# Last MoE layer: all 17 down products of a supertile in three split passes, five of the low halves made on GpSimd

### What does this kernel compute?

```python
scores = sigmoid(h @ gate_w.T)                  # 32 experts, grouped top-8 routing -> combine[t, e]
g = silu(einsum('th,eih->tei', h, w_gate))      # I = 64
u = einsum('th,eih->tei', h, w_up)
routed = einsum('tei,ehi->th', g * u * combine[:, :, None], w_down)
shared = silu(h @ sh_gate.T) * (h @ sh_up.T) @ sh_down.T
x = x + routed + shared
```

### What does the change do?

Every down product now reads split operands. The weights `Dn` go; `Dh` and `Dl` cover all 17. ScalarE makes the high half of every `t_s`. The low halves of the first five steps of each supertile (steps 2 to 6 in supertile 0) are made on GpSimd under a semaphore of their own, the others on VectorE. `t_h` and `t_l` have five buffers instead of four. GpSimd issues its gathers in steps 0 to 3 instead of 0, 2, 4, 6 and combines in steps 5 and 6 instead of 8 and 9. `pairs` and `rep` share their memory.

```diff
@@ -89,7 +89,7 @@
 
 LAG2, RB2, CB2, TB2 = 5, 4, 11, 8
 FAST, GROWN = 3, (8, 10)
-SPLIT, HB2, HALVES = 2, 4, range(5, 17)
+SPLIT, HB2 = 2, 5
 BEHIND, EARLY = 8, 5
 SC = 4
 BG = 2
@@ -134,12 +134,16 @@
 
 def halved_at():
 
-    steps, k = {}, 0
+    steps = {}
     for n, some in weighted_at().items():
-        here = [m for m in some if m % NC2 in HALVES and 1 <= m // NC2 < NS - 1]
-        steps[n + SPLIT] = [(m, k + i) for i, m in enumerate(here)]
-        k += len(here)
+        steps[n + SPLIT] = list(some)
     return steps
+
+
+def lows_by(pool):
+
+    first = {m for m in range(NS * NC2) if (2 <= m <= 6 if m < NC2 else m % NC2 < 5)}
+    return [m for m in range(NS * NC2) if (m in first) == pool]
 
 
 class Chain:
...
@@ -313,8 +319,7 @@
         t_h, t_l = (a(n, [P, HB2, ST], F32R) for n in ("t_h", "t_l"))
         Gh, Gl = (a(n, [P, NC2, P], F32R) for n in ("Gh", "Gl"))
         Uh, Ul = (a(n, [P, NC2, P], F32R) for n in ("Uh", "Ul"))
-        Dn = a("Dn", [P, NC2, P])
-        Dh, Dl = (a(n, [P, len(HALVES), P], F32R) for n in ("Dh", "Dl"))
+        Dh, Dl = (a(n, [P, NC2, P], F32R) for n in ("Dh", "Dl"))
 
         with ExitStack() as st:
             b = allocator(st)
...
@@ -379,21 +384,14 @@
         def f2_dst(g):
 
             if g < NG - 1:
-                hi, lo = ((Gh, Gl), (Uh, Ul), (Dn, None))[g // 4]
+                hi, lo = ((Gh, Gl), (Uh, Ul), (Dh, Dl))[g // 4]
                 c = g % 4 * 4
-                return [(hi[:, c:c + 4, :], lo[:, c:c + 4, :] if lo is not None else None, slice(0, 4))]
-            return [(hi[:, NP2:NC2, :], lo[:, NP2:NC2, :] if lo is not None else None, slice(n, n + 1))
-                    for n, (hi, lo) in enumerate(((Gh, Gl), (Uh, Ul), (Dn, None)))]
+                return [(hi[:, c:c + 4, :], lo[:, c:c + 4, :], slice(0, 4))]
+            return [(hi[:, NP2:NC2, :], lo[:, NP2:NC2, :], slice(n, n + 1))
+                    for n, (hi, lo) in enumerate(((Gh, Gl), (Uh, Ul), (Dh, Dl)))]
 
         def f2_bank(g):
             return bank[FB2[g]][:, :].rearrange("p (a b) -> p a b", a=4)
-
-        def f2_high_low(g):
-
-            if 9 <= g <= 11:
-                at = slice((g - 9) * 4, (g - 8) * 4)
-                return Dh[:, at, :], Dl[:, at, :]
-            return f2_dst(g)[0][:2]
 
         def f2_raw(g):
             return raw[:, g % RAWS, :].rearrange("p (a b) -> p a b", a=4)
@@ -729,15 +727,27 @@
             for h in range(2):
                 combine(1, h)
             rstd(1)
+            halved, by_pool = halved_at(), lows_by(True)
+
+            def low_t(m):
+                pool.wait_ge(F["th"], m + 1)
+                if m >= HB2:
+                    pool.wait_ge(F["dn"], m - HB2 + 1)
+                pool.tensor_tensor(t_l[:, m % HB2, :], t_s[:, m % TB2, :], t_h[:, m % HB2, :].bitcast(F32), ALU.subtract)\
+                    .then_inc(F["tlp"], 1)
+
             for i in range(NS):
                 for p in range(NC2):
                     for name, j in steps_at(i, p):
                         if name == "prstd":
                             rstd(j)
-                    if i + 2 < NS and p % 2 == 0 and p < 8:
-                        gather(i + 2, p // 2)
-                    if i + 2 < NS and p in (8, 9):
-                        combine(i + 2, p - 8)
+                    if i + 2 < NS and p < TPS:
+                        gather(i + 2, p)
+                    if i + 2 < NS and p in (5, 6):
+                        combine(i + 2, p - 5)
+                    for m in halved.get(i * NC2 + p, ()):
+                        if m in by_pool:
+                            low_t(m)
 
 
         @block.scalar
@@ -874,8 +884,6 @@
             def turned_high(g):
 
                 act.wait_ge(s_f2ps, g + 1)
-                if 9 <= g <= 11:
-                    copy(f2_high_low(g)[0], f2_bank(g))
                 for hi, lo, part in f2_dst(g):
                     ins = copy(hi, f2_bank(g)[:, part, :])
                 ins.then_inc(s_f2h, 1)
@@ -982,13 +990,12 @@
 
             halved = halved_at()
 
-            def high_t(m, k):
+            def high_t(m):
                 act.wait_ge(F["t"], m + 1)
-                if k >= HB2:
-                    act.wait_ge(F["dn"], halves[k - HB2] + 1)
-                copy(t_h[:, k % HB2, :], t_s[:, m % TB2, :]).then_inc(F["th"], 1)
-
-            halves = [m for some in halved.values() for m, _ in some]
+                if m >= HB2:
+                    act.wait_ge(F["dn"], m - HB2 + 1)
+                copy(t_h[:, m % HB2, :], t_s[:, m % TB2, :]).then_inc(F["th"], 1)
+
             silu(0)
             y_tokens(NBK - 1)
             for n in range(1, EARLY):
@@ -1009,10 +1016,13 @@
                             prep_sc(j)
                         if name == "cT":
                             prep_c(j)
-                    for m, k in halved.get(n, ()):
-                        high_t(m, k)
+                    for m in halved.get(n, ()):
+                        high_t(m)
                     if n >= EARLY:
                         silu(n)
+            for n in range(NS * NC2, NS * NC2 + SPLIT):
+                for m in halved.get(n, ()):
+                    high_t(m)
             acc_out(NS - 1)
 
 
@@ -1275,15 +1285,9 @@
             def turned_low(g):
 
                 dve.wait_ge(s_f2h, g + 1)
-                if g < 8 or 9 <= g <= 11:
-                    high, low = f2_high_low(g)
-                    tt(low, f2_bank(g), high.bitcast(F32), ALU.subtract).then_inc(s_f2l, 1)
-                if g == 8:
-                    dve.memset(spare[:, :], 0.0).then_inc(s_f2l, 1)
-                if g == NG - 1:
-                    for hi, lo, part in f2_dst(g)[:2]:
-                        ins = tt(lo, f2_bank(g)[:, part, :], hi.bitcast(F32), ALU.subtract)
-                    ins.then_inc(s_f2l, 1)
+                for hi, lo, part in f2_dst(g):
+                    ins = tt(lo, f2_bank(g)[:, part, :], hi.bitcast(F32), ALU.subtract)
+                ins.then_inc(s_f2l, 1)
 
             def sorted_low(b):
                 dve.wait_ge(B["xh"], b + 1)
@@ -1504,15 +1508,14 @@
             for n in range(3):
                 gated(n)
 
-            def low_t(m, k):
-                dve.wait_ge(F["th"], k + 1)
-                if k >= HB2:
-                    dve.wait_ge(F["dn"], halves[k - HB2] + 1)
-                tt(t_l[:, k % HB2, :], t_s[:, m % TB2, :], t_h[:, k % HB2, :].bitcast(F32), ALU.subtract)\
+            def low_t(m):
+                dve.wait_ge(F["th"], m + 1)
+                if m >= HB2:
+                    dve.wait_ge(F["dn"], m - HB2 + 1)
+                tt(t_l[:, m % HB2, :], t_s[:, m % TB2, :], t_h[:, m % HB2, :].bitcast(F32), ALU.subtract)\
                     .then_inc(F["tl"], 1)
 
-            steps, halved = weighted_at(), halved_at()
-            halves = [m for some in halved.values() for m, _ in some]
+            steps, halved, by_dve = weighted_at(), halved_at(), lows_by(False)
             for i in range(NS):
                 for p in range(NC2):
                     n = i * NC2 + p
@@ -1530,10 +1533,14 @@
                     for name, j in here:
                         if i >= 1 and name.startswith("rt_"):
                             prep[name](j)
-                    for m, k in halved.get(n, ()):
-                        low_t(m, k)
+                    for m in halved.get(n, ()):
+                        if m in by_dve:
+                            low_t(m)
                     if i >= 1 and p == SLOTS["x2"]:
                         residual(i - 1)
+            for n in range(NS * NC2, NS * NC2 + SPLIT):
+                for m in halved.get(n, ()):
+                    low_t(m)
             residual(NS - 1)
 
 
@@ -1855,7 +1862,7 @@
                     ins = transpose(bank[7][:, t * P:(t + 1) * P], yT[:, b % 2, t * P:(t + 1) * P])
                 ins.then_inc(B["yt_ps"], 1)
 
-            halves = [m for some in halved_at().values() for m, _ in some]
+            by_dve, by_pool = lows_by(False), lows_by(True)
 
             def weights_of(p):
                 return NP2 if p == 0 else p - 1
@@ -1924,19 +1931,15 @@
 
             def down_product(n):
                 j, p = n // NC2, n % NC2
-                pe.wait_ge(F["t"], n + 1)
+                if n in by_pool:
+                    pe.wait_ge(F["tlp"], by_pool.index(n) + 1)
+                else:
+                    pe.wait_ge(F["tl"], by_dve.index(n) + 1)
                 if p == 0 and j >= 1:
                     pe.wait_ge(F["accS"], j)
-                if n in halves:
-                    k = halves.index(n)
-                    pe.wait_ge(F["tl"], k + 1)
-                    w = p - HALVES[0]
-                    ins = three(bank[6][:, :], Dh[:, w, :], Dl[:, w, :], t_h[:, k % HB2, :],
-                                t_l[:, k % HB2, :], start=False, stop=(p == NC2 - 1))
-                else:
-                    ins = mm(bank[6][:, :], Dn[:, weights_of(p), :], t_s[:, n % TB2, :], start=(p == 0),
```

(13 more changed lines are left out.)

### What does the profiler show before the change?

One profiled execution on the slowest core, in us unless ns is written; L12 is line 12 of the kernel. 1 busy time (PEld: TensorE's weight loads), 2 busy tenths in 40 slices (PEclk: granted clock), 3 DMA queues, 4 the chain that ended last, 5 costly groups with the idle time before them and its releaser, 6 DMA issues.

```text
span 672.1 us, 11547 instructions
## 1 busy us (share of the span) xinstructions
PE 623.0 (93%) x3354; PEld 465.6 (69%) x3354; DVE 538.6 (80%) x1357; ACT 422.4 (63%) x779; POOL 345.7 (51%) x410
## 2 busy tenths in 40 slices
PE   7887898888869999989999999999999999999997
PEld 7664565555658888868777656776777767677873
DVE  4687799998975666876775787999999999989973
ACT  3584678765468998878985434664737466473530
POOL 5134758778776567856467672653808255000000
PEclk9687779889779999999999999999999999999999
DMA  8999014012344555654328544544536354444561
GB/s 201 305 384 272 18 32 119 29 32 64 98 133 123 175 162 169 178 152 144 114 67 200 126 96 101 153 114 131 140 100 171 95 148 123 131 109 125 146 157 32
DMA packets 77836, 90.20 MB, mean 134 GB/s; under 512 B 15361, under 2 KB 44011, under 8 KB 77774
## 3 DMA queue, kind: packets, MB, share of 16 engines
q1 hardware_dynamic: 72648, 80.96, 43.7%
q0 software_dynamic: 4288, 8.40, 4.6%
q10 hardware_dynamic: 838, 0.11, 0.1%
HBM read 64.48 MB, written 24.90 MB: 133 GB/s over the span
## 4 chain that ended last, share of the span: by engine, by line
PE 57%; DVE 12%; POOL 10%; issue 6%; ACT 2%; DMA 1%; DVEq 0%; ACTq 0%; POOLq 0%
PE bank L1644 9%; PE bank L1646 9%; PE bank L1645 9%; PE pair_banks L1937 7%; PE pair_banks L1546 4%; PE score_banks L1644 4%; POOL x_sorted L619 4%; PE score_banks L1646 4%; PE score_banks L1645 4%; PE pair_banks L1644 2%; PE pair_banks L1646 2%; PE pair_banks L1645 2%; POOL yg L694 2%; DMA yg<-y_sorted,posi 1%; POOL sm L603 1%
## 5 line engine op out<-in xcount | busy, mean ns | idle before, releaser
L981 ACT ACTIVATE r_s<-bank 128x512 f32<-128x512 f32 x136 | 80.7, 595 | 67.4 <-PE bank L1646 64.1
L1452 DVE TENSOR_TENSOR t_s<-rc_s,bcb 128x512 f32<-128x512 f32 x128 | 89.0, 698 | 4.8 <-PE pair_banks L1937 4.8
L619 POOL DMA_INDIRECT x_sorted<-xsb,posi x64 | 63.8, 997 | 31.0 <-DVE xsb L1248 16.2
L694 POOL DMA_INDIRECT yg<-y_sorted,posi x64 | 68.6, 1071 | 18.1 <-issue 17.6
L1439 DVE TENSOR_TENSOR rc_s<-r_s,score_banks 128x512 f32<-128x512 f32 x90 | 61.1, 679 | 17.8 <-ACT r_s L981 14.3
L1644 PE MATMUL bank<-fxh,Gh 128*128 128x512 f32 x136 | 73.2, 538 | 0.0
L746 ACT ACTIVATE t_h<-t_s 128x512 fp32r<-128x512 f32 x72 | 45.3, 629 | 42.1 <-DVE t_s L1452 27.5
L1937 PE MATMUL pair_banks<-t_s,Dn 128*128 128x512 f32 x128 | 63.1, 591 | 0.0
L1511 DVE TENSOR_TENSOR t_l<-t_s,t_h 128x512 fp32r<-128x512 f32 x72 | 53.7, 745 | 0.2
L1646 PE MATMUL bank<-fxh,Gl 128*128 128x512 f32 x136 | 53.7, 395 | 0.0
L1645 PE MATMUL bank<-fxl,Gh 128*128 128x512 f32 x136 | 53.4, 392 | 0.0
(11 more groups left out here) (335 smaller groups left out, 1833.2 us busy)
## 6 DMA issues: line engine op xcount, KB each, us to landing
bcb<-c_rows SPq DMA_DIRECT2D x128, 256.0 KB, 4.1
wraw<-in_L_xattn_W SPq DMA_DIRECT2D x46, 256.0 KB, 3.0
x_sorted<-wraw SPq DMA_DIRECT2D x1, 5888.0 KB, 18.8
y_sorted<-wraw SPq DMA_DIRECT2D x1, 5888.0 KB, 33.7
xg<-x_sorted SPq DMA_DIRECT2D x23, 256.0 KB, 2.7
y_sorted<-ysb SPq DMA_DIRECT2D x23, 256.0 KB, 2.0
ctxb<-in_ctx SPq DMA_DIRECT2D x8, 256.0 KB, 5.5
out<-x_all SPq DMA_DIRECT2D x8, 256.0 KB, 4.3
```

The lines of the kernel that those rows point to most:

```text
L619: pool.indirect_dma_start(out=xs, out_offset=bass.IndirectOffsetOnAxis(ap=posi[:, m, c:c + 1], axis=0), in_=xsb[:, m % SC, :], in_offset=N ...
L694: pool.indirect_dma_start(out=yg[:, j % 2, t, c, :], out_offset=None, in_=ys, in_offset=bass.IndirectOffsetOnAxis(ap=posi[:, j * TPS + t, ...
L981: act.activation(r_s[:, n % RB2, :], bank[n % 3][:, :], ACT.Silu).then_inc(F["act"], 1)
L1452: tt(t_s[:, n % TB2, :], rc_s[:, n % CB2, :], bcb[:, p - 1, :], ALU.mult).then_inc(F["t"], 1)
```

### How fast was the old version?

| | |
|---|---|
| runs (3), us | 672.88, 671.49, 668.54; median 671.49 |
| profiled execution, us | 674.18 |
| its span, us | 672.1 |
| mean granted TensorE clock | 0.954 |
| busy: PE, PEld, DVE, ACT, POOL | 93%, 69%, 80%, 63%, 51% of the span |
| last layer | about 360 us to the end |

### Faster or slower?

Run time went up by 4.9%.

The changed kernel takes 705.24 us (median of 10 runs, 702.41 to 708.21), the kernel before beside it 672.52 us (668.54 to 674.15): a ratio of 1.0486, 95% interval 1.046 to 1.0513. The forecast was 666.0 us, 659.5 to 673.0. The profiled execution has a span of 705.2 us against 672.1.

The account below looks back on a forecast made before the run. TensorE was taken as the bound, with VectorE close behind; supertiles 0 and 7 would give about 4.5 us and the middle six about 1, so 671.5 - 5.5 = 666.0 us, range 659.5 to 673.0.

Parts of the forecast that it names:

- this layer is bound by TensorE, with VectorE close behind: From about 360 us to the end: TensorE busy 30.00 and 28.92 of 30 us, VectorE 29.04 and 28.17.
- some 9 us of slack: Middle six supertiles, in the case for a slower kernel: VectorE's idle time, 4% of 220 us, could absorb GpSimd's hold.
- two thirds idle: ScalarE was said to have this much idle time for 64 more high halves at 0.63 us each.
- The price of a GpSimd subtraction: Each costs VectorE 0.3 to 0.5 us, 1.5 to 2.5 us a middle supertile; its own length about 1.04 us.
- The ends: Supertiles 0 and 7: about 4.5 us won, of 5.4 us less TensorE work.
- had room: Supertiles 0 and 7: VectorE could take 12 more low halves in each, 8.4 us each at about 0.7.
- 0.16 us a product: TensorE's saving per down product, 0.86 us plain against 0.70 split; 10.2 us over 64 products.
- VectorE's count in the middle stays at 12: Supertiles 1 to 6: VectorE makes as many low halves per supertile as before the change.
- The way to the other side: GpSimd holds VectorE 0.56 us each, 17 us against 9 slack: 8 lost, 4.5 won at the ends, about 675 us.

### Why was the prediction wrong?

**Main cause.** The change made the kernel slower by 4.9% because GpSimd's 40 subtractions held up VectorE, which set the pace of the layer's middle, for about as long as VectorE would have spent on them itself. With those 40 subtractions left out, and the high halves read in their place, the changed kernel took 679.05 us against 705.24; with all of them on VectorE, 697.93. With 40 such subtractions added to the kernel before, whose results nobody read, it took 690.37 against 671.90.

**The step that failed: "this layer is bound by TensorE, with VectorE close behind".** It was read from stretches in which TensorE was busy for 30.00 of 30 us and VectorE for 29.04. In supertiles 1 to 6 it was the other way round. A supertile took 39.16 us; TensorE's work in it, once nothing kept it waiting, was 37.15 us with three passes throughout, about 38 with five plain products (5 x 0.16 more). With the three passes in and GpSimd's part out, the time of a supertile stayed at 39.16 us; with every low half left out it fell to 37.15, and VectorE was then busy for 28.99 us in place of 37.3. A full TensorE row hid this because the ends of matmuls are modelled and their records overlap: they are 0.39 to 0.40 us long and start every 0.23. The numbers that told it were there: 17 x 6 up and gate passes at 0.23, 12 split products at 0.70 and 5 plain ones at 0.86 are 36.2 us, and some small transposes, less than the 39.1 us that a supertile took.

**The slack that followed from it.** The prediction gave VectorE "some 9 us of slack" in the middle six supertiles, 4% of 220 us of idle time. None of it could be used: VectorE's added 3.4 us of busy time came out as 3.3 us of period. Of the 1.9 us a supertile that VectorE was idle, 1.3 are waits for ScalarE's silu; that they come from a loop through TensorE and ScalarE back to VectorE is likely, but no run shows it. The slack of ScalarE was misread too, without harm: it was called two thirds idle, and the two stretches have it busy for 15.89 and 15.21 of 30 us.

**The price of a GpSimd subtraction.** The mechanism, that VectorE waits behind GpSimd, was named, and 0.3 to 0.5 us each expected; VectorE's groups grew by 24.8 us for 40, 0.62 each: 9.1 us in the weighting, 5.3 in the low halves (against the run without GpSimd's part), and 4.4 and 6.0 in two small routing operations of 128x32 and 128x4 that nobody had counted. The forecast also took 1.04 us for the length of a subtraction from a multiply of the attention stage; it is 1.29 in the middle period, and the same operation on split weights in the first MoE layer took 1.29 already before the change. The Trainium skill, "GPSIMD Engine Reference", section "4.1 Engine selection", puts two-input elementwise work on GpSimd at about twice VectorE's time; the trace agrees, 1.29 us against 0.68.

**The ends.** The prediction expected 4.5 us from supertiles 0 and 7, since TensorE saves 0.16 us on each of 34 products and VectorE "had room". With these two supertiles put back to plain products the kernel took 690.73 us, 14.5 less: they lost where they were to gain. Without GpSimd's part they are still 2.3 and 1.5 us longer than before, as 12 low halves each on VectorE make TensorE wait for them (3.10, 1.75 and 1.24 us in supertile 0, 1.94 and 1.34 in the last); that saving did exist, the last stage fell from 20.6 to 17.3 us when no low halves were made. Supertile 0 loses another 8.2 us with GpSimd's part: 4.77 us are TensorE's wait for low halves queued behind a combine that waited for gathers, 2.6 the matmuls at the lower clock behind it. How much of it is VectorE held up, as in the middle, isn't separated; the idle subtractions alone made this stage 5.1 us longer.

The last stage's other 2.5 us aren't shown to be GpSimd's. TensorE's waits for VectorE's low halves are the same there with GpSimd's subtractions (0.55, 1.95 and 1.31 us) as without (0.55, 1.94 and 1.34), and GpSimd had made its last low half at 677.6 us. In the profiled execution of the changed kernel the granted clock then stood at 0.50 from 693.4 to 696.4 us, and 12 matmuls followed each other every 0.43 us; in that of the kernel without GpSimd's part it was 1.00 behind the same waits. The changed kernel first, then the one without:

```profile
693.44 0.79 PE L1651 MATMUL pair_banks<-t_h,Dh 128*128 128x512 f32 x1 [1.31 <-DVE t_l L1515]
```

```profile
664.77 0.50 PE L1648 MATMUL pair_banks<-t_h,Dh 128*128 128x512 f32 x1 [1.34 <-DVE t_l L1512]
```

**What held.** 0.16 us a product was about right: without low halves the last stage gave 3.3 us over its 17 products, against 2.7 by that price. In supertile 0 the same run gave nothing: 63.6 us to the first copy, as before, with 1.9 us of TensorE's waits for high halves. That VectorE's count in the middle stays at 12 held as well, 99 operations a period against 100. The way to the other side that was named, 17 us from GpSimd's hold less 9 us of slack and 4.5 won at the ends, 675 us, had the right cause for the middle, and its 17 us are near the 17.5 that GpSimd's low halves cost there; with no slack, the stages gave +14.4 at the ends in place of -4.5 and +19.7 in the middle: 671.5 + 34.1 = 705.6 us.

**What stays open.** The first of the middle periods is 1.4 us longer than before even without GpSimd's part; that it is VectorE's backlog from supertile 0 was not tried. Nor was a list for GpSimd with the low halves ahead of the combine. Whether the lower clock in the last stage comes in most executions of the changed kernel or only in the one profiled isn't known.

### What carries over to other kernels?

Moving elementwise work from VectorE to GpSimd was no offload here, with both reading SBUF: five subtractions of 1.29 us on GpSimd made a supertile 3.3 us longer, and on VectorE 2.9 (42.09 against 39.16 us). To say which engine bounds a stretch, sum its work at the spacing of its instructions and compare it with the period; a busy row of 30 of 30 doesn't prove it. And look at what stands ahead of a new consumer's operand in its engine's list: a wait for a gather there is a wait for TensorE.

### What did the runs show of the hardware?

Even a small VectorE operation can pay for a long GpSimd one: a `tensor_scalar` on 128x4 took 1.17 us in place of 0.17, and over seven supertiles that one line grew from 1.2 to 7.2 us. Operations that read an operand from PSUM (`rc_s`, 678 ns with and without GpSimd's subtractions) and `MAX8` and `MATCH_REPLACE8` weren't stretched. The Trainium skill, "SBUF — State Buffer", section "Who interferes with whom", says that `tensor_tensor` with both inputs in SBUF contends with GpSimd's reads, and that `tensor_scalar` can contend, in its two-port modes; the 128x32 and 128x4 operations agree.
